# A decoder layer on eight cores: the router's top two by max and match_replace, their weights by a tangent

## Time and profile before

| | |
|---|---|
| time, median of 3 runs | 306.37 us (305.74 to 307.84) |
| the profiled execution's own time | 305.77 us |
| its span, slowest of 8 cores | 303.8 us (cores 4 and 7; the fastest, core 5, 300.3) |
| granted TensorE clock, core 4 and core 7 | 0.983 and 0.998 |
| busy share of the span: TensorE, VectorE, ScalarE, GpSimd | 92%, 92%, 78%, 19% |
| TensorE's longest wait in the last stage, cores 3, 4, 5 and 7 alike | 2.7 us, before the turn of pair 0 |
| `w_low` on VectorE (L587) | 150 operations, 191.4 us |
| HBM traffic | 82.31 MB, mean 271 GB/s |

### The profile page before, as it was taken

How to read it: one execution, slowest core, us unless ns; L and a number is a source line. 1 busy time by engine, 2 the same in 40 slices (tenths; PEclk the granted TensorE clock), 3 DMA queues, 4 the chain that set the end, 5 groups by cost and what they waited for, 6 DMA issues and landing times.

```text
span 303.8 us, 4298 instructions; the slowest of 8 cores (300.3 to 303.8 us)
## 1 busy us (share of the span) xinstructions
PE 279.4 (92%) x1419; PEld 224.4 (74%) x1419; DVE 278.2 (92%) x433; ACT 238.0 (78%) x439; POOL 58.2 (19%) x52
## 2 busy tenths in 40 slices
PE   6749789899899999999898999999999999699996
PEld 2538567687687787887686888888888867488885
DVE  2498999999999999998998989999999989999993
ACT  3387988879669787995989998987978775787940
POOL 1051035506326145042002101101101000000000
PEclk9797999999999999999999999999999999799999
DMA  6999999777858868799779999998998972979801
GB/s 151 289 353 338 321 323 311 259 247 289 278 198 257 274 263 276 235 277 331 292 250 297 337 316 341 370 337 299 313 292 275 284 270 58 362 229 287 325 0 35
DMA packets 13414, 82.31 MB, mean 271 GB/s; under 512 B 1744, under 2 KB 2256, under 8 KB 3920
## 3 DMA queue, kind: packets, MB, share of 16 engines
q1 hardware_dynamic: 13392, 82.04, 82.2%
HBM read 81.77 MB, written 0.26 MB: 270 GB/s over the span
## 4 chain that ended last, share of the span: by engine, by line
PE 45%; issue 16%; DVE 16%; POOL 11%; DMA 6%; ACT 5%; SPq 1%; POOLq 0%; ACTq 0%; DVEq 0%
DVE w_low L587 9%; PE ps_proj L117 8%; PE ps_proj L119 8%; PE ps_proj L118 8%; DMA raw<-in_v 4%; PE ps_out L117 4%; PE ps_out L119 4%; PE ps_out L118 4%; POOL tok_q L960 3%; POOL z L975 3%; PE ps_turn L1094 3%; ACT w_high L312 2%; POOL ssq L968 2%; DMA raw<-in_xq 2%; PE ps_y L1206 2%
## 5 line engine op out<-in xcount | busy, mean ns | idle before, releaser
L587 DVE TENSOR_TENSOR w_low<-raw,w_high 128x1024 fp32r<-128x1024 f32 x150 | 191.4, 1313 | 6.6 <-ACT w_high L312 6.5
L312 ACT ACTIVATE w_high<-raw 128x1024 fp32r<-128x1024 f32 x150 | 150.2, 1069 | 11.3 <-DMA raw<-in_k 3.5
L117 PE MATMUL ps_proj<-w_high,xt_high 128*128 128x512 f32 x152 | 64.0, 421 | 8.1 <-DVE w_low L587 5.1
L119 PE MATMUL ps_proj<-w_high,xt_low 128*128 128x512 f32 x152 | 61.3, 403 | 0.0
L118 PE MATMUL ps_proj<-w_low,xt_high 128*128 128x512 f32 x152 | 61.2, 402 | 0.0
L117 PEld LDWEIGHTS ps_proj<-w_high,xt_high 128*128 128x128 f32 x152 | 29.6, 195 | 17.0 <-DVE w_low L587 9.1
L119 PEld LDWEIGHTS ps_proj<-w_high,xt_low 128*128 128x128 f32 x152 | 29.6, 195 | 6.7
L118 PEld LDWEIGHTS ps_proj<-w_low,xt_high 128*128 128x128 f32 x152 | 29.7, 196 | 5.5
L117 PE MATMUL ps_out<-w_high,left_high 128*128 128x512 f32 x76 | 31.6, 416 | 0.0
L119 PE MATMUL ps_out<-w_high,left_low 128*128 128x512 f32 x76 | 30.1, 396 | 0.0
L118 PE MATMUL ps_out<-w_low,left_high 128*128 128x512 f32 x76 | 30.0, 395 | 0.0
(11 more groups left out here) (211 smaller groups left out, 439.8 us busy)
## 6 DMA issues: line engine op xcount, KB each, us to landing
raw<-in_gu SPq DMA_DIRECT2D x10, 1024.0 KB, 6.1
raw<-in_q SPq DMA_DIRECT2D x8, 1024.0 KB, 7.6
raw<-in_gate SPq DMA_DIRECT2D x8, 1024.0 KB, 7.3
raw<-in_o SPq DMA_DIRECT2D x8, 1024.0 KB, 5.1
raw<-in_xk SPq DMA_DIRECT2D x8, 1024.0 KB, 8.5
raw<-in_xv SPq DMA_DIRECT2D x8, 1024.0 KB, 7.2
raw<-in_xq SPq DMA_DIRECT2D x8, 1024.0 KB, 8.1
raw<-in_xo SPq DMA_DIRECT2D x8, 1024.0 KB, 7.1
```

What stands on the lines that cost most here:

```text
L117: pe.matmul(out, lh, rh, start=first, stop=False)
L119: return pe.matmul(out, ll, rh, start=False, stop=last)
L312: act.activation(w_high[:, c % SPLIT, half(h), :], raw[:, c % RAW, half(h), :], ACT.Copy).then_inc(act_high, 1)
L587: dve.tensor_tensor(w_low[:, c % SPLIT, half(h), :], raw[:, c % RAW, half(h), :], w_high[:, c % SPLIT, half(h), :].bitcast(F32), ALU.subtr ...
```

```diff
-            if n == 0:
-                act.wait_ge(dve_logit, 1)
-                act.activation(share[:, :], rest[:, :], ACT.Exp).then_inc(act_share, 1)
+            if n == 1:
+                act.wait_ge(dve_lead, 1)
+                act.activation(lean, lead, ACT.Tanh, scale=0.5).then_inc(act_lean, 1)
...
-        def route(position):
-
-            low_due(position)
-            best, key, v1, v2, both, inverse_sum, sum_exp = (route_col[:, i:i + 1] for i in range(7))
+        def pick_two():
+
+            logits, first, second = logit[:, 0:NEXP], best[:, 0:1], best[:, 1:2]
             dve.wait_ge(pe_logit, 1)
-            then(dve.tensor_copy(logit[:, :], ps_score[:, NEXP:2 * NEXP]))
-            then(dve.tensor_tensor(logit[:, :], logit[:, :], ps_score[:, 0:NEXP], ALU.add))
-            then(dve.tensor_reduce(best, logit[:, :], AX_X, ALU.max))
-            dve.tensor_scalar(rest[:, :], logit[:, :], best, None, ALU.subtract).then_inc(dve_logit, 1)
-            low_due(position + 1)
-            dve.wait_ge(act_share, 1)
-            then(dve.tensor_reduce(sum_exp, share[:, :], AX_X, ALU.add))
-            then(dve.reciprocal(inverse_sum, sum_exp))
-            then(dve.tensor_scalar(share[:, :], share[:, :], inverse_sum, None, ALU.mult))
-            left_over = share
-            for value, one in ((v1, first_hit), (v2, second_hit)):
-                then(dve.tensor_reduce(value, left_over[:, :], AX_X, ALU.max))
-
-                then(dve.scalar_tensor_tensor(out=hit[:, :], in0=left_over[:, :], scalar=value, in1=col("order"),
-                                              op0=ALU.is_equal, op1=ALU.mult))
-                if value is v1:
-                    gate_times_up(0)
-                then(dve.tensor_reduce(key, hit[:, :], AX_X, ALU.max))
-                then(dve.tensor_scalar(one[:, :], hit[:, :], key, None, ALU.is_equal))
-                if value is v1:
-                    then(dve.scalar_tensor_tensor(out=rest[:, :], in0=first_hit[:, :], scalar=-2.0, in1=share[:, :],
-                                                  op0=ALU.mult, op1=ALU.add))
-                    left_over = rest
-            then(dve.tensor_tensor(both, v1, v2, ALU.add))
-            then(dve.reciprocal(both, both))
-            then(dve.tensor_tensor(hit[:, :], first_hit[:, :], second_hit[:, :], ALU.add))
-            then(dve.tensor_tensor(hit[:, :], hit[:, :], share[:, :], ALU.mult))
-            then(dve.tensor_scalar(comb[:, :], hit[:, :], both, None, ALU.mult))
-
-
+            then(dve.tensor_copy(logits, ps_score[:, NEXP:2 * NEXP]))
+            then(dve.tensor_tensor(logits, logits, ps_score[:, 0:NEXP], ALU.add))
+            then(dve.max(best[:, :], logits))
+            dve.tensor_tensor(lead, first, second, ALU.subtract).then_inc(dve_lead, 1)
+            then(dve.tensor_copy(chosen[:, 0:TOP_K], best[:, 0:TOP_K]))
+            then(dve.match_replace(rest[:, :], chosen[:, :], logit[:, :], TAKEN))
+            then(dve.tensor_scalar(side[:, :], logits, first, -0.5, ALU.is_equal, ALU.add))
+
+        def share_two():
+
+            dve.wait_ge(act_lean, 1)
+            then(dve.tensor_scalar(share[:, :], side[:, :], lean, 0.5, ALU.mult, ALU.add))
+            then(dve.scalar_tensor_tensor(out=comb[:, :], in0=rest[:, 0:NEXP], scalar=TAKEN, in1=share[:, :],
+                                          op0=ALU.is_equal, op1=ALU.mult))
+
+        then(dve.memset(logit[:, NEXP:], NO_LOGIT))
+        then(dve.memset(chosen[:, TOP_K:], NO_LOGIT))
...
         low_due(position)
-        route(position + 1)
+        pick_two()
+        low_due(position + 1)
+        gate_times_up(0)
+        low_due(position + 2)
         position += 3
         for n in range(1, NPAIR):
+            if n == SHARED_PAIRS:
+                share_two()
```

More of the change, by code:

```diff
@@ L39 @@
 LN_FLOOR = 1e-37
+TOP = 8
+TOP_K = 2
+NO_LOGIT, TAKEN = -3e38, -2e38
 RAW = 5
@@ L99 @@
 for _name, _width in (("cos", P), ("sin", P), ("upto", P), ("causal", P), ("pick", NH), ("dt_bias", NH), ("A_log", NH),
-                      ("gnorm", 1), ("ln_w", KT), ("order", NEXP)):
+                      ("gnorm", 1), ("ln_w", KT)):
     _start = sum(w.stop - w.start for w in COLUMNS.values())
@@ L179, in build @@
     silu, mz = sb("silu", [P, 2, P]), sb("mz", [P, 2, 2, P])
-    logit, share, rest, hit, first_hit, second_hit, comb = (
-        sb(s, [P, NEXP]) for s in ("logit", "share", "rest", "hit", "first_hit", "second_hit", "comb"))
-    route_col = sb("route_col", [P, 8])
+    logit, rest = sb("logit", [P, NEXP + TOP]), sb("rest", [P, NEXP + TOP])
+    best, chosen = sb("best", [P, TOP]), sb("chosen", [P, TOP])
+    side, share, comb = (sb(s, [P, NEXP]) for s in ("side", "share", "comb"))
+    route_col = sb("route_col", [P, 2])
     proj = [psum(f"ps_proj{i}") for i in range(RING)]
@@ L219, in build @@
         sem(s) for s in ("pe_xtp", "dve_xtp", "pe_xy", "act_at", "dve_at"))
-    act_router, dve_router, pe_logit, dve_logit, act_share, comb_ready = (
-        sem(s) for s in ("act_router", "dve_router", "pe_logit", "dve_logit", "act_share", "comb_ready"))
+    act_router, dve_router, pe_logit, dve_lead, act_lean = (
+        sem(s) for s in ("act_router", "dve_router", "pe_logit", "dve_lead", "act_lean"))
     act_silu, dve_mz, pe_mtz, act_mzt, dve_mzt, out_ready = (
@@ L248, in build @@
     mean, variance = mean_var[:, 0:1], mean_var[:, 1:2]
+    lead, lean = route_col[:, 0:1], route_col[:, 1:2]
     std, rstd, h_square, h_rms, h_inverse, factor, warm = (norm_col[:, i:i + 1] for i in range(7))
@@ L1372, in _lay_out @@
              "dt_bias": np.tile(a["L0_attn_dt_bias"], (P, 1)), "A_log": np.tile(a["L0_attn_A_log_bias"], (P, 1)),
-             "gnorm": a["L0_attn_gnorm_w"].reshape(P, 1), "ln_w": a["L0_xattn_ln_weight"].reshape(KT, P).T,
-             "order": np.tile(np.arange(NEXP, 0, -1, dtype=np.float32), (P, 1))}
+             "gnorm": a["L0_attn_gnorm_w"].reshape(P, 1), "ln_w": a["L0_xattn_ln_weight"].reshape(KT, P).T}
     shared["const"] = np.concatenate([const[name] for name in COLUMNS], axis=1)
```

## The result

The changed kernel took 304.55 us, median of 11 runs (303.52 to 305.48), against 306.37 us before, the median over 11 runs. The ratio is 0.993, 95% interval 0.9909 to 0.9951: about 2.1 us less (1.5 to 2.8); the two medians differ by 1.8 us.

A forecast was written before the change was run, and what follows sets the result against it. The prediction took VectorE to bound the kernel at the start of the last stage: 4.5 us of small operations go, about 2.0 us come, so 306.4 - 2.5 = 303.9 us, range 302.4 to 305.4.

The forecast's parts named there:

- VectorE bounds the start of the stage: Start of the last stage: on core 7 the chain of waits lies on VectorE, going over to TensorE only at 269.07 us.
- the second wait: TensorE idle 0.86 us before the second half of the first down projection, awaiting the second pair's low part; most stays.
- 4.5 us go, 2.0 us come, if max and match_replace are of the size of the others: Router's work on VectorE: old small operations of 4.5 us leave, nine new ones of about 2.0 us come; 2.5 us go.
- VectorE sets the gain; TensorE's first wait nearly closes and most of the second stays; TensorE could take up to 3.5 us: Start of the last stage: of TensorE's waits, 2.67 us before the first pair's turn nearly closes, most of 0.86 us stays.
- TensorE's limit: The most TensorE could take at the start of the last stage: its two idle times, 2.67 + 0.86 = 3.5 us.
- Cores with a fallen clock may regain more, but the slowest decides: Cores whose clock fell to 0.66 after the idle time may regain more than others; the slowest core decides; no size given.
- Tangent and silu might need two table loads: ScalarE, between silu of pair 0 and pair 1: without a shared table, two 1.28 us loads take back about 0.7 us.
- 306.4 - 2.5 = 303.9 us: Whole kernel: the time before less the 2.5 us that go from VectorE's chain gives the forecast time.

## Why the prediction was right

The main cause: the router's arithmetic lay on VectorE's chain, on which TensorE waited in the first 18 us of the last stage, and with nine small operations in place of 21 that chain got 2.6 us shorter. Adding 2.5 us of small copies back to the changed kernel at the same place gave the time of the kernel before (306.51 us, ratio to it 0.9989, 0.9962 to 1.0016).

- *VectorE bounds the start of the stage.* Right. Before, the chain of waits stayed on VectorE up to the second half of the first down projection on the five cores whose clock held; on the three others it went over to TensorE at the turn of pair 0, as TensorE then ran at its lower clock and the second wait was gone. With the change that half starts on all cores 15.77 us after the last xt_low instead of 18.37 us, 2.60 us earlier, and mz of pair 2 at 12.43 instead of 15.03 us, 2.60 us earlier too.
- *4.5 us go, 2.0 us come, if max and match_replace are of the size of the others.* Right within 0.1 us: the seven operations took 1.45 us and the two late ones 0.47 us, 1.92 us in all. Max took 0.18 us and match_replace 0.26 us.
- *VectorE sets the gain; TensorE's first wait nearly closes and most of the second stays; TensorE could take up to 3.5 us.* Right as to who sets the gain and which wait closes. The wait of 2.67 us before the turn of pair 0 is gone, that of 0.86 us is unchanged. One term was low, without an effect on the sum: TensorE's limit, put at 2.67 + 0.86 = 3.5 us. With the router's arithmetic left out altogether VectorE ran 1.74 us further ahead, and the second half of the first down projection started at 14.3 us, 4.1 us earlier than before; of the 1.46 us beyond the change, 0.8 to 1.0 us reached the end of the stage.
- *Cores with a fallen clock may regain more, but the slowest decides.* True for this change, but only half of the matter. Before, the clock fell on three of eight cores (0.66 to 0.68 from 260 to 265 us), and their stages were at most some 0.3 us longer, as TensorE would have had to wait for VectorE later in any case: core 0 went from 48.90 to 46.20 us, core 1, whose clock had held, from 48.57 to 46.18 us. The price shows only once VectorE is short: with the new arithmetic and the product of pair 0 put behind the third chunk's subtraction, TensorE waited 2.26 us, the clock fell on five cores, and these ended the stage 1.6 us later than the three others. So in this trace the early product is worth 0.9 us where the clock holds and 2.5 us where it falls (some 1.4 us in the time of the kernel, by the two ratios), though the prediction gave the order no term of its own. With the old arithmetic and the new order the kernel took 308.82 us, ratio to before 1.0058 (1.0022 to 1.0093). The arithmetic makes the gain and the order keeps it.
- *Tangent and silu might need two table loads.* They need none: no load stands between them, so nothing was taken back. What it would have cost is seen in the kernel with the old arithmetic in the new order, which has the exponential in the tangent's place: two loads of 1.28 us, VectorE waited 1.31 us for the silu behind them, and the product of pair 1 came 9.7 us after the last xt_low, 0.7 us later than in the changed kernel. The Trainium skill, "ScalarE activation tables: per-element evaluation and per-set limits", section "What a function is on this engine", says that two functions in one set need no switch and that two in different sets are one load of 1283 ns apart. The trace agrees on the load, with 1.28 us; that tangent and silu share a set is read from the missing load.
- *306.4 - 2.5 = 303.9 us.* The step that VectorE's work gives came out (2.6 us), but not all of it reached the end: the stage got 2.1 to 2.7 us shorter, 2.4 us in the median of the cores. The same matmul sequence ran up to 1% slower (from the turn of pair 4 to that of pair 5 5.77 to 5.79 us instead of 5.72 to 5.75). So it did in the three other kernels with the new arithmetic (5.76 to 5.79), and not in the one with the old arithmetic in the new order (5.72 to 5.75); why stays open. The total fell by 2.1 us (1.5 to 2.8) by the ratio, to a median of 304.55 us. The cores reach the last stage 3.3 us apart before and 3.8 us apart after, so the time of the slowest core carries this spread too. The forecast lies 0.65 us from the median and inside the range.

Not tried: whether the 0.86 us wait can be closed by an earlier split of the second pair.

## What to carry to other kernels

Where one engine runs without a gap and another waits for it, count the first one's small operations: 21 of 0.16 to 0.23 us each, on tiles of 128x16 and less, were worth 4.5 us, and nine that did the same work took 1.9 us. A shorter chain pays only if the hand-over to the waiting engine comes early as well; where that engine's clock can fall while it waits, a line in the wrong place costs more than its wait. The gain ends where the other engine's slack ends: its waits in the trace before, here 2.67 + 0.86 us, give it roughly (with the router's arithmetic left out the second half of the first down projection came 4.1 us earlier).

## What the runs showed of the hardware

After an idle time of 2.26 us of TensorE the clock fell from its upper to its lower level on five cores of eight, in one execution of one program, and held on three. After 2.5 us (the changed kernel with twelve copies added) it fell on seven of eight, after 2.67 us (the kernel before) on three of eight, after 3.8 us (old arithmetic, new order) on all eight: each in one execution. On the core where the drop was followed in the trace, with an idle time of 2.26 us, it came 1.6 us after TensorE had begun to work again (matmuls at 0.23 us up to 261.6 us, at 0.43 us from 261.86 us, first turn at 260.22 us). MATCH_REPLACE8 is preceded by a MATCH_VALUE_LOAD, which started 0.07 us ahead of it; both together took 0.26 us, one operation with a scalar operand 0.23 us.
